# x1 statistics one tile further ahead, and the last FFN product in two column ranges, in a gated two-block kernel

## The chip, the core and the metric

The kernel runs on one core of a Trainium2 chip. The metric is the device time of one execution in microseconds (us); lower is better. Engines are named as in the profile: PE (TensorE, matmuls; PEld its weight loads), DVE (VectorE), ACT (ScalarE), POOL (GpSimd) and SP.

## The reference

1024 tokens (4 × 256) of width 256 go through two gated residual blocks. Block 1 is an expert FFN with the context tensor in place of all three weights, one of four experts by token id. Block 2 is a linear layer with a low-rank addition, one of eight experts by the largest router logit:

```
x = x + tanh(g_xattn) * expert_ffn(layernorm(x), token_ids, ctx, ctx, ctx)
base  = layernorm(x) @ W_base.T + b_base
e     = argmax(softmax(layernorm(x) @ router_W.T))
delta = (layernorm(x) @ A[e].T) @ Bw[e].T
x = x + tanh(g_ffn) * (base + 2 * delta)
```

## The kernel before

All work goes by tiles of 128 tokens; there are T = 8. The tokens are sorted by expert, so a tile is gathered row by row and its result is scattered row by row to the output. Every engine has its own program, written out in the order in which it issues; semaphores join them. A loop over `ITERATIONS` (i) runs on PE, DVE and ACT. Block 1 works in 11 passes (i = 0 to 10, and two iterations to drain). The second half begins at i = `FFN_AT`, with j = i − `FFN_AT` as its counter, and does block 2 for tile t as follows.

- PE turns x1, the result of block 1 (`turn_x1`, L594, two 128 × 128 transposes into `ps_x1T` or `ps_aT`). ACT copies it rounded into `x1T_hi` (`x1_upper`, L479); DVE takes the rest into `x1T_lo` (`x1_lower`, L883).
- PE multiplies (`ffn_product`, L685): six matmuls (two halves of the width; hi·hi, hi·lo and lo·hi in each) of 392 columns, which are 256 columns of base, 128 of the low-rank A of all experts and 8 logits, into one of four banks (`ps_second`: `ps_ffn0`, `ps_ffn1`, `ps_xT`, `ps_h`).
- DVE finds the largest logit and its index (L910, L918) and keeps the columns of that expert as `hm` (`keep_expert`, L925). PE turns `hm` (`turn_hm`, L627, into `ps_hmT`), ACT and DVE split it into `hmT_hi` (L479) and `hmT_lo` (L883), and PE adds the delta to the base columns (`delta_product`, L692, three matmuls of 256 columns).
- ACT measures x1: `stats2` is one pass for the mean (L513) and one for the sum of squares (L516), each with a row that reads the accumulator; the second waits for the first, and a pair waits for the pair before it. DVE makes the variance (`variance2`, L914); POOL raises two tiles' variances to the power −1/2 (`rstd_second`, L404).
- DVE joins it all (`residual2`, L932: delta and base × `rstd2` + x1 and bias, which POOL added at L400), and POOL stores the tile (`store`, L408, an indirect DMA).

In iteration j, PE's order is `ffn_product(j-1)`, `turn_x1(j+1)`, `delta_product(j-3)`, `turn_hm(j-2)`. ACT's is `stats2(j)`, `hm_upper(j-2)`, `x1_upper(j+1)`. DVE's is `variance2(j-1)`, `top_logit(j-1)`, `top_expert(j-1)`, `residual2(j-3)`, `hm_lower(j-2)`, `keep_expert(j-1)`, `x1_lower(j+1)`. At j = 0, tiles 0 and 1 are turned and split ahead of the statistics. POOL adds the eight biases first, then alternates one power (two tiles) with two stores; store t comes two places behind the power of tile t.

The code as it was, around the places that change:

Of the kernel before, what the change touches and what calls it, by code (L numbers as in the profile page):

```python
# [25 lines left out]
P = 128  # L26
# [8 lines left out]
def build_block(nc, x, token_ids, ctx_w, g_xattn, g_ffn, w_base, b_base, router_w, lora_a, lora_b, out):  # L35
# [25 lines left out]
    RSTD_LATER = [(3, 5), (5, 7), (7, 8)]  # L61

    FFN_WEIGHTS_AT = 7
    STORES_BEHIND = 2

    WARM = {"start": 6, "ctx": 4, "x0": 8, "h0": 3}
    LOADED = 4
# [16 lines left out]
    with ExitStack() as stack:  # L84
        def sb(name, shape, dt=F32):
            return stack.enter_context(nc.sbuf_tensor(name, shape, dt))
# [17 lines left out]
        iota_part = sb("iota_part", [P, 1])  # L104
        token = sb("token", [P, C, 2])
        lora_expert = sb("lora_expert", [P, GR])
        minus_half = sb("minus_half", [P, 2])


        ids = sb("ids", [P, C], I32)  # L110
# [81 lines left out]
        ps_first = [ps_h, ps_hmT]  # L192

        ps_y_turns = [ps_y, ps_ffn[1]]

        def y_of(p):
            return ps_y_turns[p % 2][:, 0:D]
# [92 lines left out]
        def column(v, n):  # L290
            return v[:, n:n + 1]
# [11 lines left out]
        def a_tile(t):  # L303
            return 0 <= t < T
# [18 lines left out]
        def _(pool):  # L323
# [75 lines left out]
                pool.wait_ge(x1_done, passes_before_ffn(t))  # L399
                pool.tensor_tensor(res[:, t], xs[:, t], bias[:], ALU.add).then_inc(biased, 1)  # L400

            def rstd_second(t):
                pool.wait_ge(var2_done, t + 2)
                pool.tensor_tensor(rstd2[:, t:t + 2], var2[:, t:t + 2], minus_half[:], ALU.pow).then_inc(rstd2_done, 2)  # L404

            def store(t):
                pool.wait_ge(result_done, t + 1)
# [2 lines left out]

            for t in range(T):
                add_bias(t)
            for t in range(T):
                if t >= STORES_BEHIND:
                    store(t - STORES_BEHIND)
                if t % 2 == 0:
                    rstd_second(t)
            for t in range(T - STORES_BEHIND, T):
                store(t)
            pool.wait_ge(rows_out, 16 * T)  # L420

# [1 line left out]
        def _(sc):  # L423
# [75 lines left out]
                sc.activation(silu[:, p % 2], ps_first[p % 2][:, 0:D], ACT.Silu, scale=column(rstd1, COL[p])).then_inc(silu_done, 1)  # L499

            def hm_upper(t):
                upper(t, ps_hmT, P, hmT_hi[:, t % 2], hmT_done, hmT_hi_done, delta_done)

            def x1_upper(t):
                upper(t, ps_x1_turned[t % 2], D, two(x1T_hi, t), x1T_done, x1T_hi_done, ffn_done)
# [20 lines left out]
            for i in ITERATIONS:  # L526
                j = i - FFN_AT
                for t in TURN_IN.get(i - 1, ()):
                    x_upper(t)
                if a_pass(i):  # L530
                    silu_of(i)
                if i == 0:
                    x_upper(1)
                for t in CENTRE_IN.get(i, ()):
                    centre(t)
                if a_pass(i - 1):
                    upper(i - 1, ps_aT, D, two(aT_hi, i - 1), aT_done, aT_hi_done, y_done)
                if j == 0:
                    x1_upper(0)
                    x1_upper(1)  # L540
                if a_tile(j):
                    stats2(j)
                if a_tile(j - 2):
                    hm_upper(j - 2)
                if j >= 1 and a_tile(j + 1):
                    x1_upper(j + 1)
                for e in EXTRA_COPIED_IN.get(i, ()):
                    extra_x(e)
                if i < 4:
                    ffn_mean(i)  # L550
                if 0 <= i - FFN_WEIGHTS_AT < KC:
                    ffn_upper(i - FFN_WEIGHTS_AT)
                if i == FFN_WEIGHTS_AT + KC:
                    lora_b_upper()

        @block.tensor
        def _(pe):
# [62 lines left out]

            def turn_hm(t):
                pe.wait_ge(hm_done, t + 1)
                if t >= 1:
                    pe.wait_ge(hmT_lo_done, t)
                else:
                    pe.wait_ge(act_done, NP)
                pe.transpose(ps_hmT[:, 0:P], hm[:, t % 2], ident[:]).then_inc(hmT_done, 1)  # L627

            expert = {}

# [39 lines left out]
            def ffn_product(t):  # L670
                pe.wait_ge(x1T_lo_done, t + 1)
                if t == 0:
                    pe.wait_ge(ffn_lo_done, KC)
                    pe.wait_ge(lora_b_lo_done, 1)
                if t == 1:
                    pe.wait_ge(x1_done, NP)
                if t == 2:
                    pe.wait_ge(xT_lo_done, T)
                if t == 3:
                    pe.wait_ge(act_done, NP)  # L680
                if t >= NB:
                    pe.wait_ge(result_done, t - NB + 1)
                for k in range(KC):
                    for m, (v, w) in enumerate(passes(x1T_hi[:, t % 2, k], x1T_lo[:, t % 2, k], ffn_hi[:, k], ffn_lo[:, k])):
                        last = pe.matmul(ps_second[t % NB][:, 0:FW], v, w, start=(k == 0 and m == 0),  # L685
                                         stop=(k == KC - 1 and m == 2), skip_group_check=True)
                last.then_inc(ffn_done, 1)

            def delta_product(t):
                pe.wait_ge(hmT_lo_done, t + 1)  # L690
                for m, (v, w) in enumerate(passes(hmT_hi[:, t % 2], hmT_lo[:, t % 2], lora_b_hi[:], lora_b_lo[:])):
                    last = pe.matmul(ps_second[t % NB][:, 0:D], v, w, start=False, stop=(m == 2), skip_group_check=True)  # L692
                last.then_inc(delta_done, 1)

            def keep_warm(n):
# [34 lines left out]
            for i in ITERATIONS:  # L730
                j = i - FFN_AT
                if a_tile(j - 1):
                    ffn_product(j - 1)
                if j >= 1 and a_tile(j + 1):
                    turn_x1(j + 1)
                if a_pass(i):
                    first_product(i)
                if a_pass(i - 1):
                    turn_a(i - 1)
                if a_pass(i - 2):  # L740
                    second_product(i - 2)
                if LOADED + i < T:
                    load_expert(LOADED + i)
                if i == 0:
                    turn_x(1)
                for t in TURN_IN.get(i, ()):
                    turn_x(t)
                if j == 0:
                    turn_x1(0)
                    turn_x1(1)  # L750
                if a_tile(j - 3):
                    delta_product(j - 3)
                if a_tile(j - 2):
                    turn_hm(j - 2)
                if 0 <= i - FFN_WEIGHTS_AT < KC:
                    turn_ffn(i - FFN_WEIGHTS_AT)
                if i == FFN_WEIGHTS_AT + KC:
                    turn_lora_b()

        @block.vector  # L760
        def _(dve):
# [166 lines left out]
            def residual2(t):  # L928
                dve.wait_ge(delta_done, t + 1)
                dve.wait_ge(rstd2_done, t + 1)  # L930
                dve.wait_ge(biased, t + 1)
                dve.scalar_tensor_tensor(out=res[:, t], in0=ps_second[t % NB][:, 0:D], scalar=column(rstd2, t),  # L932
                                         in1=res[:, t], op0=ALU.mult, op1=ALU.add).then_inc(result_done, 1)

            def hm_lower(t):
                lower(t, ps_hmT, P, hmT_hi[:, t % 2], hmT_lo[:, t % 2], hmT_hi_done, hmT_lo_done, delta_done)

            def x1_lower(t):
                lower(t, ps_x1_turned[t % 2], D, two(x1T_hi, t), two(x1T_lo, t), x1T_hi_done, x1T_lo_done, ffn_done)
# [20 lines left out]
            for i in ITERATIONS:  # L960
                j = i - FFN_AT
                for t in TURN_IN.get(i - 1, ()):
                    x_lower(t)
                if a_tile(j - 1):
                    variance2(j - 1)
                    top_logit(j - 1)
                for t in CENTRE_IN.get(i, ()):
                    aggregate(t)
                if a_pass(i):
                    gate_h(i)  # L970
                if i == 0:
                    x_lower(1)
                for t in CENTRE_IN.get(i, ()):
                    add_eps(t)
                if a_tile(j - 1):
                    top_expert(j - 1)
                if a_pass(i - 1):
                    lower(i - 1, ps_aT, D, two(aT_hi, i - 1), two(aT_lo, i - 1), aT_hi_done, aT_lo_done, y_done)
                if a_tile(j - 3) and not a_pass(i - 2):
                    residual2(j - 3)  # L980
                if a_tile(j - 2):
                    hm_lower(j - 2)
                if a_tile(j - 1):
                    keep_expert(j - 1)
                if j >= 1 and a_tile(j + 1):
                    x1_lower(j + 1)
                if j == 0:
                    x1_lower(0)
                    x1_lower(1)
                if a_pass(i - 2):  # L990
                    residual1(i - 2)
                if a_tile(j - 3) and a_pass(i - 2):
                    residual2(j - 3)
                for t in MEASURE_IN.get(i, ()):
                    measure(t)
                if 0 <= i - FFN_WEIGHTS_AT < KC:
                    ffn_lower(i - FFN_WEIGHTS_AT)
                if i == FFN_WEIGHTS_AT + KC:
                    lora_b_lower()
                if i == EXTRA_AT - 1:  # L1000
                    for e in range(1, E):
                        extra_rstd(e)
# [24 lines left out]
```

## Time and profile before

| | us |
|---|---|
| median of 3 runs (65.92 to 66.08) | 66.02 |
| the profiled execution | 65.89 |
| its span, first to last instruction | 64.1 |
| PE busy | 50.3 (79%) |
| DVE busy | 43.3 (68%) |
| ACT busy | 37.0 (58%) |
| POOL busy | 35.5 (55%) |

Busy shares are means over the whole span. The second half, from about 41 us on, is the part that matters here; a row of the trace is one instruction with its start, its duration, its engine and line, and, in brackets, how long the engine idled before it and who released it. Where one row starts before the one before it has ended, the engine has begun the next instruction while the last one drains, so the distance between two starts is the cost of an instruction in a queue.

### The profile page before, as it was taken

How to read it: one execution, taken by the hardware profiler on the slowest of the kernel's cores; microseconds unless marked ns; L12 is line 12 of the kernel's file. 1: busy time of each engine (PE TensorE's matmuls, PEld its weight loads, DVE VectorE, ACT ScalarE, POOL GpSimd, SP SyncE). 2: the span in 40 equal slices, each digit the busy share in tenths (PEclk: the TensorE clock that was granted, in tenths of full speed). 3: DMA queues.
4: the chain of work that ended last, by engine and by line, in shares of the span. 5: the costliest groups of instructions: out<-in, count | busy, mean ns of one | idle time of the engine just before them, and what ended most of it. 6: DMA issues, size and time to landing. Idle time of an engine off the chain costs nothing.

```text
span 64.1 us, 1277 instructions
## 1 busy us (share of the span) xinstructions
PE 50.3 (79%) x333; PEld 40.6 (63%) x333; DVE 43.3 (68%) x170; ACT 37.0 (58%) x109; POOL 35.5 (55%) x65
## 2 busy tenths in 40 slices
PE   0996989776869998987999996859999999943000
PEld 0332754334758986966988995749999999832000
DVE  3049892489777987977487676556699999975000
ACT  5311776356797687579665662089998899220000
POOL 5902078888583701669910000299968878788600
PEclk9999999999999999999999999999999999998555
DMA  0469993533303100000000000000000222222220
GB/s 0 31 149 347 358 182 92 125 77 100 87 28 113 54 0 0 0 0 5 0 0 0 0 10 0 0 0 0 0 5 0 87 82 87 87 82 82 82 82 0
DMA packets 4951, 3.90 MB, mean 61 GB/s; under 512 B 2888, under 2 KB 4432, under 8 KB 4944
## 3 DMA queue, kind: packets, MB, share of 16 engines
q0 software_dynamic: 768, 2.10, 11.0%
q1 hardware_dynamic: 3888, 1.72, 10.7%
q8 instruction: 3, 0.05, 0.4%
q10 hardware_dynamic: 288, 0.00, 0.2%
q14 instruction: 4, 0.03, 0.2%
HBM read 2.77 MB, written 1.05 MB: 60 GB/s over the span
## 4 chain that ended last, share of the span: by engine, by line
PE 45%; DMA 13%; DVE 10%; issue 9%; POOL 8%; ACT 8%; SPq 1%; DVEq 0%; ACTq 0%
DMA ctx_nat<-in_ctx 7%; PE ps_ffn L685 7%; PE ps_h L648 6%; PE ps_y L648 6%; PE ps_hmT L648 6%; DMA xs<-in_x,row_of 5%; POOL out_x L408 5%; PE ps_aT L594 4%; PE ps_x1T L594 3%; ACT xc L484 2%; PE ps_ffn L648 2%; ACT silu L499 2%; PE ps_xT L685 2%; ACT aT_hi L479 2%; POOL xs L362 2%
## 5 line engine op out<-in xcount | busy, mean ns | idle before, releaser
L400 POOL TENSOR_TENSOR res<-xs,bias 128x256 f32<-128x256 f32 x8 | 5.6, 737 | 9.0 <-DVE xs L905 9.0
L362 POOL DMA_INDIRECT xs<-in_x,row_of x8 | 7.9, 992 | 3.7 <-issue 1.9
L408 POOL DMA_INDIRECT out_x<-res,row_of x8 | 8.1, 1010 | 2.9 <-DVE res L932 1.7
L698 PE MATMUL ps_ffn<-warm 128*128 128x512 bf16 x21 | 6.4, 452 | 1.5 <-DVE warm L773 1.5
L368 POOL TENSOR_TENSOR rstd<-var,minus_half 128x2 f32<-128x2 f32 (+1 forms) x5 | 3.3, 652 | 6.0 <-DVE var L872 6.0
L648 PE MATMUL ps_h<-ctx_hi,xT 128*128 (+1 forms) x24 | 5.9, 306 | 0.3 <-DVE xT L943 0.3
L883 DVE TENSOR_TENSOR aT_lo<-ps_aT,aT_hi 128x256 fp32r<-128x256 f32 x11 | 4.6, 421 | 1.8 <-ACT aT_hi L479 1.6
L648 PE MATMUL ps_hmT<-ctx_hi,xT 128*128 (+1 forms) x20 | 4.9, 306 | 0.4 <-ACT xT L470 0.4
L484 ACT ACTIVATE xc<-xs,mv 128x256 f32<-128x256 f32 x8 | 4.0, 504 | 1.8 <-DVE mv L868 1.6
L864 DVE BATCH_NORM_STATS2 stat<-xs 128x6 f32<-128x256 f32 x8 | 3.4, 420 | 2.1 <-DMA xs<-in_x,row_of 2.1
L479 ACT ACTIVATE aT_hi<-ps_aT 128x256 fp32r<-128x256 f32 x11 | 4.1, 373 | 1.2 <-PE ps_aT L594 1.2
L594 PE MATMUL ps_aT<-ident,act 128*128 128x128 f32 x22 | 4.2, 273 | 0.6 <-DVE aT_lo L883 0.6
L698 PEld LDWEIGHTS ps_ffn<-warm 128*128 128x128 bf16 x21 | 2.1, 110 | 3.9 <-DVE warm L773 1.5
L648 PEld LDWEIGHTS ps_h<-ctx_hi,xT 128*128 128x128 f32 x24 | 4.1, 188 | 0.8 <-issue 0.8
L499 ACT ACTIVATE silu<-ps_h,rstd 128x256 f32<-128x256 f32 x6 | 2.8, 475 | 2.7 <-PE ps_h L648 2.7
L516 ACT ACTIVATE stat_out<-xs,neg_mean 128x256 f32<-128x256 f32 x8 | 4.1, 510 | 0.3
L648 PE MATMUL ps_y<-ctx_hi,aT_hi 128*128 (+1 forms) x12 | 3.9, 323 | 0.2 <-DVE aT_lo L883 0.2
L648 PEld LDWEIGHTS ps_hmT<-ctx_hi,xT 128*128 128x128 f32 x20 | 3.4, 189 | 0.8 <-ACT xT L470 0.6
L479 ACT ACTIVATE hmT_hi<-ps_hmT 128x128 fp32r<-128x128 f32 x8 | 2.2, 275 | 3.0 <-PE ps_hmT L627 3.0
L889 DVE SCALAR_TENSOR_TENSOR act<-ps_h,rstd,silu 128x256 f32<-128x256 f32 x6 | 2.9, 483 | 1.3 <-ACT silu L499 1.3
L685 PE MATMUL ps_ffn<-ffn_hi,x1T_hi 128*128 128x392 f32 x8 | 3.1, 386 | 0.7 <-DVE x1T_lo L883 0.7
L499 ACT ACTIVATE silu<-ps_hmT,rstd 128x256 f32<-128x256 f32 x5 | 2.4, 474 | 2.2 <-PE ps_hmT L648 2.2
(191 smaller groups left out, 179.0 us busy)
## 6 DMA issues: line engine op xcount, KB each, us to landing
ctx_nat<-in_ctx SPq DMA_DIRECT2D x4, 256.0 KB, 4.9
ffn_nat<-in_L_ffn_W_base SPq DMA_DIRECT2D x1, 256.0 KB
ffn_nat<-in_L_ffn_A SPq DMA_DIRECT2D x1, 128.0 KB
bias_raw<-in_L_ffn_b_base SPq DMA_DIRECT2D x1, 128.0 KB, 5.0
lora_b_nat<-in_L_ffn_Bw SPq DMA_DIRECT2D x2, 64.0 KB, 4.6
xs<-in_x,row_of POOLq DMA_INDIRECT x8, 3.1
out_x<-res,row_of POOLq DMA_INDIRECT x8
ids<-in_itok_BxS SPq DMA_DIRECT2D x1, 4.0 KB, 2.7
```

What stands on the lines that cost most here:

```text
L362: pool.indirect_dma_start(xs[:, t, :], None, x_rows, bass.IndirectOffsetOnAxis(row_of[:, t:t + 1], 0)).then_inc(rows_in[t], 16)
L400: pool.tensor_tensor(res[:, t], xs[:, t], bias[:], ALU.add).then_inc(biased, 1)
L408: pool.indirect_dma_start(out_rows, bass.IndirectOffsetOnAxis(column(row_of, t), 0), res[:, t, :], None).then_inc(rows_out, 16)
L479: sc.activation(hi, ps[:, 0:n], ACT.Copy).then_inc(done, 1)
L484: sc.activation(xc[:, t], xs[:, t], ACT.Identity, bias=mv1[:, t, 0:1], scale=-1.0).then_inc(centred, 1)
L499: sc.activation(silu[:, p % 2], ps_first[p % 2][:, 0:D], ACT.Silu, scale=column(rstd1, COL[p])).then_inc(silu_done, 1)
L516: sc.activation(stat_out[:], xs[:, t], ACT.Square, bias=column(neg_mean2, t), accum_out=column(sumsq2, t)).then_inc(sumsq2_done, 1)
L594: last = pe.transpose(ps[:, k * P:(k + 1) * P], source[:, k * P:(k + 1) * P], ident[:])
L648: last = pe.matmul(ps, v, w, start=(k == 0 and m == 0), stop=(k == KC - 1 and m == 2))
L685: last = pe.matmul(ps_second[t % NB][:, 0:FW], v, w, start=(k == 0 and m == 0), stop=(k == KC - 1 and m == 2), skip_group_check=True)
L698: pe.matmul(ps_ffn[0][:], warm[:, 0:P], warm[:], start=True, stop=True)
L883: dve.tensor_tensor(lo, ps[:, 0:n], hi.bitcast(F32), ALU.subtract).then_inc(lo_done, 1)
```

## The change

Five edits, all in the second half:

- `stats2` of tile t moves from iteration t to iteration t−1 on ACT, where it stands ahead of `x1_upper(t)`; `variance2` moves on DVE likewise. At the start, tiles 0 and 1 are measured in iteration 0.
- The powers are taken for 3, 2 and 3 tiles: ahead of store 0, store 2 and store 4.
- The last tile's six products become twelve: first the 136 columns of A and logits, then the 256 of base, into a bank of their own (`ps_x1T`).
- The last tile's `hm` is turned into `ps_aT`, on PE ahead of the delta of tile 6.
- On DVE the last tile's `keep_expert` stands ahead of `hm_lower(6)`, and the residuals of tiles 5, 6 and 7 stand behind the `hm_lower` of their iteration.

```diff
+    RSTD2_BEFORE_STORE = {2: (3, 5), 4: (5, 8)}
+    LAST = T - 1
...
+        def ps_hmT_of(t):
+            return (ps_x1_turned[LAST % 2] if t == LAST else ps_hmT)[:, 0:P]
+
+        def ps_base_of(t):
+            return (ps_x1_turned[(LAST - 1) % 2] if t == LAST else ps_second[t % NB])
...
             for t in range(T):
                 add_bias(t)
+            rstd_second(0, 3)
             for t in range(T):
-                if t >= STORES_BEHIND:
-                    store(t - STORES_BEHIND)
-                if t % 2 == 0:
-                    rstd_second(t)
-            for t in range(T - STORES_BEHIND, T):
+                if t in RSTD2_BEFORE_STORE:
+                    rstd_second(*RSTD2_BEFORE_STORE[t])
                 store(t)
...
-                if a_tile(j):
-                    stats2(j)
+                if j == 0:
+                    stats2(0)
+                    stats2(1)
+                elif j > 0 and a_tile(j + 1):
+                    stats2(j + 1)
                 if a_tile(j - 2):
                     hm_upper(j - 2)
...
+                if t < LAST:
+                    columns(ps_second[t % NB], 0, FW).then_inc(ffn_done, 1)
+                else:
+                    columns(ps_second[t % NB], D, FW).then_inc(ffn_done, 1)
+                    columns(ps_base_of(t), 0, D)
...
+                if j - 2 == LAST:
+                    turn_hm(j - 2)
                 if a_tile(j - 3):
                     delta_product(j - 3)
-                if a_tile(j - 2):
+                if a_tile(j - 2) and j - 2 < LAST:
                     turn_hm(j - 2)
...
+                if j == 1:
+                    variance2(0)
                 if a_tile(j - 1):
-                    variance2(j - 1)
+                    if a_tile(j):
+                        variance2(j)
                     top_logit(j - 1)
...
-                if a_tile(j - 3) and not a_pass(i - 2):
+                if a_tile(j - 3) and not a_pass(i - 2) and j - 1 < LAST:
                     residual2(j - 3)
+                if j - 1 == LAST:
+                    keep_expert(j - 1)
                 if a_tile(j - 2):
                     hm_lower(j - 2)
-                if a_tile(j - 1):
+                if a_tile(j - 1) and j - 1 < LAST:
                     keep_expert(j - 1)
...
-                if a_tile(j - 3) and a_pass(i - 2):
+                if a_tile(j - 3) and (a_pass(i - 2) or j - 1 >= LAST):
                     residual2(j - 3)
```

What this moves, at three places. ACT, the first iterations of the second half, before; `x1T_hi` comes for tiles 0, 1 and then 2, `stat_out` is a pair of statistics:

```order
L479 ACTIVATE x1T_hi<-ps_x1T 128x256
L479 ACTIVATE x1T_hi<-ps_aT 128x256
L513 ACTIVATE stat_out,neg_mean<-xs 128x256
L516 ACTIVATE stat_out,sumsq<-xs,neg_mean 128x256
L513 ACTIVATE stat_out,neg_mean<-xs 128x256
L516 ACTIVATE stat_out,sumsq<-xs,neg_mean 128x256
L479 ACTIVATE x1T_hi<-ps_x1T 128x256
L513 ACTIVATE stat_out,neg_mean<-xs 128x256
```

ACT, the same place, now:

```order
L485 ACTIVATE x1T_hi<-ps_aT 128x256
L519 ACTIVATE stat_out,neg_mean<-xs 128x256
L522 ACTIVATE stat_out,sumsq<-xs,neg_mean 128x256
L519 ACTIVATE stat_out,neg_mean<-xs 128x256
L522 ACTIVATE stat_out,sumsq<-xs,neg_mean 128x256
L519 ACTIVATE stat_out,neg_mean<-xs 128x256
L522 ACTIVATE stat_out,sumsq<-xs,neg_mean 128x256
L485 ACTIVATE x1T_hi<-ps_x1T 128x256
```

Three pairs of statistics stand between the `x1T_hi` of tiles 1 and 2 where two stood.

DVE, its last rows, before; `ps_ffn1`, `ps_xT` and `ps_h` are the banks of tiles 5, 6 and 7:

```order
L914 TENSOR_SCALAR var2<-sumsq2 128x1
L910 MAX top8<-ps_h 128x8
L918 MAX_INDEX top_index<-top8,ps_h 128x8
L932 SCALAR_TENSOR_TENSOR res<-ps_ffn1,rstd2,res 128x256
L883 TENSOR_TENSOR hmT_lo<-ps_hmT,hmT_hi 128x128
L925 SCALAR_TENSOR_TENSOR hm<-lora_expert,top_index,ps_h 128x128
L932 SCALAR_TENSOR_TENSOR res<-ps_xT,rstd2,res 128x256
```

DVE, the same place, now:

```order
L931 MAX top8<-ps_h 128x8
L939 MAX_INDEX top_index<-top8,ps_h 128x8
L946 SCALAR_TENSOR_TENSOR hm<-lora_expert,top_index,ps_h 128x128
L904 TENSOR_TENSOR hmT_lo<-ps_hmT,hmT_hi 128x128
L953 SCALAR_TENSOR_TENSOR res<-ps_ffn1,rstd2,res 128x256
L904 TENSOR_TENSOR hmT_lo<-ps_aT,hmT_hi 128x128
L953 SCALAR_TENSOR_TENSOR res<-ps_xT,rstd2,res 128x256
```

`hm` of tile 7 has moved up by two rows, and the residual of tile 5 from ahead of `hmT_lo` of tile 6 to behind it.

PE, from the last of the tile 7 products to the turning of its `hm`, before:

```order
L685 MATMUL ps_h<-ffn_hi,x1T_lo 128x392
L692 MATMUL ps_ffn1<-lora_b_hi,hmT_hi 128x256
L692 MATMUL ps_ffn1<-lora_b_lo,hmT_hi 128x256
L692 MATMUL ps_ffn1<-lora_b_hi,hmT_lo 128x256
L627 MATMUL ps_hmT<-ident,hm 128x128
L692 MATMUL ps_xT<-lora_b_hi,hmT_hi 128x256
```

PE, the same place, now; the last 136-column product, and then the six of the base columns:

```order
L698 MATMUL ps_h<-ffn_hi,x1T_lo 128x136
L698 MATMUL ps_x1T<-ffn_hi,x1T_hi 128x256
L698 MATMUL ps_x1T<-ffn_lo,x1T_hi 128x256
L698 MATMUL ps_x1T<-ffn_hi,x1T_lo 128x256
L698 MATMUL ps_x1T<-ffn_hi,x1T_hi 128x256
L698 MATMUL ps_x1T<-ffn_lo,x1T_hi 128x256
L698 MATMUL ps_x1T<-ffn_hi,x1T_lo 128x256
L711 MATMUL ps_ffn1<-lora_b_hi,hmT_hi 128x256
L711 MATMUL ps_ffn1<-lora_b_lo,hmT_hi 128x256
L711 MATMUL ps_ffn1<-lora_b_hi,hmT_lo 128x256
L638 MATMUL ps_hmT<-ident,hm 128x128
L638 MATMUL ps_aT<-ident,hm 128x128
```

The base products of tile 7 now stand ahead of the delta of tile 5 and the turning of `hm` 6.

## Rows read from the trace of the kernel before

**Rows 1.** Chain of waits, one tile of the second half: start us, us, engine and line.

```profile
51.15 1.07 PE ps_ffn L685 x6
52.22 0.22 PE ps_aT L594 x2
52.44 0.36 PE ps_h L692 x3
52.80 0.12 PE ps_hmT L627
```

**Rows 2.** ACT in order of time: start us, us, engine line op out<-in [idle before].

```profile
42.44 0.42 ACT L513 ACTIVATE stat_out<-xs 128x256 f32<-128x256 f32 x1
...
43.68 0.42 ACT L513 ACTIVATE stat_out<-xs 128x256 f32<-128x256 f32 x1
...
44.64 0.19 ACT L516 ACTIVATION_READ_ACCUMULATOR stat_out<-xs,neg_mean 128x1 f32 x1
44.73 0.36 ACT L479 ACTIVATE x1T_hi<-ps_x1T 128x256 fp32r<-128x256 f32 x1
...
51.18 0.28 ACT L479 ACTIVATE hmT_hi<-ps_hmT 128x128 fp32r<-128x128 f32 x1 [0.17 <-PE ps_hmT L627]
...
56.02 0.28 ACT L479 ACTIVATE hmT_hi<-ps_hmT 128x128 fp32r<-128x128 f32 x1 [1.27 <-PE ps_hmT L627]
```

**Rows 3.** DVE in order of time, start of the second half.

```profile
44.17 0.18 DVE L910 MAX8 top<-ps_ffn 128x8 f32<-128x8 f32 x1 [0.40 <-PE ps_ffn L685]
...
44.66 0.35 DVE L925 SCALAR_TENSOR_TENSOR hm<-lora_expert,top_index,ps_ffn 128x128 f32<-128x128 f32 x1
...
45.12 0.42 DVE L883 TENSOR_TENSOR x1T_lo<-ps_x1T,x1T_hi 128x256 fp32r<-128x256 f32 x1
```

**Rows 4.** PE in order of time, start of the second half.

```profile
42.79 0.45 PE L685 MATMUL ps_ffn<-ffn_hi,x1T_hi 128*128 128x392 f32 x1 [0.71 <-DVE x1T_lo L883]
...
45.49 0.27 PE L627 MATMUL ps_hmT<-ident,hm 128*128 128x128 f32 x1
45.60 0.45 PE L685 MATMUL ps_xT<-ffn_hi,x1T_hi 128*128 128x392 f32 x1
45.89 0.34 PE L685 MATMUL ps_xT<-ffn_lo,x1T_hi 128*128 128x392 f32 x1
```

**Rows 5.** DVE in order of time, tail.

```profile
54.47 0.47 DVE L932 SCALAR_TENSOR_TENSOR res<-ps_ffn,rstd,res 128x256 f32<-128x256 f32 x1
...
55.30 0.15 DVE L914 TENSOR_SCALAR var<-sumsq 128x1 f32<-128x1 f32 x1
55.56 0.17 DVE L910 MAX8 top<-ps_h 128x8 f32<-128x8 f32 x1
...
55.93 0.47 DVE L932 SCALAR_TENSOR_TENSOR res<-ps_ffn,rstd,res 128x256 f32<-128x256 f32 x1
56.34 0.29 DVE L883 TENSOR_TENSOR hmT_lo<-ps_hmT,hmT_hi 128x128 fp32r<-128x128 f32 x1
56.54 0.34 DVE L925 SCALAR_TENSOR_TENSOR hm<-lora_expert,top_index,ps_h 128x128 f32<-128x128 f32 x1
```

**Rows 6.** POOL in order of time, tail.

```profile
46.73 0.74 POOL L404 TENSOR_TENSOR rstd<-var,minus_half 128x2 f32<-128x2 f32 x1
...
55.22 0.96 POOL L408 DMA_INDIRECT out_x<-res,row_of  x1 [0.44 <-DVE res L932]
56.20 0.72 POOL L404 TENSOR_TENSOR rstd<-var,minus_half 128x2 f32<-128x2 f32 x1
57.11 1.04 POOL L408 DMA_INDIRECT out_x<-res,row_of  x1 [0.20 <-issue]
58.45 0.96 POOL L408 DMA_INDIRECT out_x<-res,row_of  x1 [0.30 <-issue]
59.71 0.96 POOL L408 DMA_INDIRECT out_x<-res,row_of  x1 [0.30 <-issue]
```

**Rows 7.** Busy time by stretch: us, PE, PEld, DVE, ACT, POOL, granted clock, DMA, GB/s.

```profile
42.00:44.00 2.00, 1.29 (x8) 1.17 (x8) 1.30 (x4) 1.88 (x7) 2.00 (x4) 1.00 0.00 0
```

More of the change, by code:

```diff
@@ L63, in build_block @@
     FFN_WEIGHTS_AT = 7
-    STORES_BEHIND = 2
+    RSTD2_BEFORE_STORE = {2: (3, 5), 4: (5, 8)}
+    LAST = T - 1
     WARM = {"start": 6, "ctx": 4, "x0": 8, "h0": 3}
@@ L106, in build_block @@
         lora_expert = sb("lora_expert", [P, GR])
-        minus_half = sb("minus_half", [P, 2])
+        minus_half = sb("minus_half", [P, 3])
         ids = sb("ids", [P, C], I32)
@@ L400, in add_bias, with rstd_second @@
                 pool.tensor_tensor(res[:, t], xs[:, t], bias[:], ALU.add).then_inc(biased, 1)
-            def rstd_second(t):
-                pool.wait_ge(var2_done, t + 2)
-                pool.tensor_tensor(rstd2[:, t:t + 2], var2[:, t:t + 2], minus_half[:], ALU.pow).then_inc(rstd2_done, 2)
+            def rstd_second(t, end):
+                pool.wait_ge(var2_done, end)
+                pool.tensor_tensor(rstd2[:, t:end], var2[:, t:end], minus_half[:, 0:end - t], ALU.pow).then_inc(rstd2_done, end - t)
             def store(t):
@@ L501, in hm_upper @@
             def hm_upper(t):
-                upper(t, ps_hmT, P, hmT_hi[:, t % 2], hmT_done, hmT_hi_done, delta_done)
+                upper(t, ps_hmT_of(t), P, hmT_hi[:, t % 2], hmT_done, hmT_hi_done, delta_done)
             def x1_upper(t):
@@ L622, in turn_hm @@
                 pe.wait_ge(hm_done, t + 1)
-                if t >= 1:
+                if t == LAST:
+                    pe.wait_ge(x1T_lo_done, T)
+                elif t >= 1:
                     pe.wait_ge(hmT_lo_done, t)
@@ L626, in turn_hm @@
                     pe.wait_ge(act_done, NP)
-                pe.transpose(ps_hmT[:, 0:P], hm[:, t % 2], ident[:]).then_inc(hmT_done, 1)
+                pe.transpose(ps_hmT_of(t), hm[:, t % 2], ident[:]).then_inc(hmT_done, 1)
             expert = {}
@@ L682, in ffn_product, with columns @@
                     pe.wait_ge(result_done, t - NB + 1)
[L683 to L687, printed above, removed]
+                def columns(ps, lo, hi):
+                    for k in range(KC):
+                        for m, (v, w) in enumerate(passes(x1T_hi[:, t % 2, k], x1T_lo[:, t % 2, k],
+                                                          ffn_hi[:, k, lo:hi], ffn_lo[:, k, lo:hi])):
+                            last = pe.matmul(ps[:, lo:hi], v, w, start=(k == 0 and m == 0),
+                                             stop=(k == KC - 1 and m == 2), skip_group_check=True)
+                    return last
+                if t < LAST:
[3 more added lines that the diff above has]
+                    columns(ps_base_of(t), 0, D)
             def delta_product(t):
@@ L691, in delta_product @@
                 for m, (v, w) in enumerate(passes(hmT_hi[:, t % 2], hmT_lo[:, t % 2], lora_b_hi[:], lora_b_lo[:])):
-                    last = pe.matmul(ps_second[t % NB][:, 0:D], v, w, start=False, stop=(m == 2), skip_group_check=True)
+                    last = pe.matmul(ps_base_of(t)[:, 0:D], v, w, start=False, stop=(m == 2), skip_group_check=True)
                 last.then_inc(delta_done, 1)
@@ L931, in residual2 @@
                 dve.wait_ge(biased, t + 1)
-                dve.scalar_tensor_tensor(out=res[:, t], in0=ps_second[t % NB][:, 0:D], scalar=column(rstd2, t),
+                dve.scalar_tensor_tensor(out=res[:, t], in0=ps_base_of(t)[:, 0:D], scalar=column(rstd2, t),
                                          in1=res[:, t], op0=ALU.mult, op1=ALU.add).then_inc(result_done, 1)
             def hm_lower(t):
-                lower(t, ps_hmT, P, hmT_hi[:, t % 2], hmT_lo[:, t % 2], hmT_hi_done, hmT_lo_done, delta_done)
+                lower(t, ps_hmT_of(t), P, hmT_hi[:, t % 2], hmT_lo[:, t % 2], hmT_hi_done, hmT_lo_done, delta_done)
             def x1_lower(t):
```

## The prediction

> **What bounds the kernel now.** Read first the chain of waits, from the back: its last three microseconds are stores on GpSimd, one behind the other, and before 53 us it is TensorE without a gap. In it one tile of the second half costs TensorE 1.07 us for the six FFN products, 0.22 for the two turnings of x1, 0.36 for the three delta products and 0.11 to 0.12 for the turning of hm, together 1.76 us, and the next tile's products start where these end [rows 1]. So whatever delays one tile's FFN product delays all later ones: TensorE has nothing left to catch up with.
>
> Then read ScalarE's timeline at the start of the second half. The two statistics of a tile take 1.24 us when another pair follows (tile 0's starts at 42.44, tile 1's at 43.68) and 1.05 us when something else follows: x1T_hi of tile 2 starts at 44.73, 0.09 us behind the start of the last row of tile 1's pair [rows 2]. ScalarE does not idle there; it is the pair of tile 1 that x1T_hi of tile 2 waits for. DVE's x1T_lo of that tile follows at 45.12 [rows 3], and the FFN products of tile 2 start at 45.60 [rows 4], while TensorE's last piece of other work, the turning of hm of tile 0 (45.49 to 45.76), is still running. So there is no slack on either engine at that point. Later it is ScalarE that waits for TensorE, by 0.17 us at 51.18 [rows 2].
>
> At the end read DVE's timeline against GpSimd's. Tile 5's residual starts at 55.93, but its store only at 57.11, since the power of tiles 6 and 7 stands between it and store 4. After that the stores follow at 1.34 and 1.26 us, the last starting at 59.71 [rows 5, 6]. What comes behind the last store's start is 64.1 − 59.71 = 4.39 us, which I leave as it is.
>
> **The head: one more pair of statistics in front of x1T_hi of tile 2.** The change moves the pair of every tile t from iteration t to iteration t−1, where it stands ahead of x1T_hi of the same tile. In the steady state that only swaps one pair for another. In the first iteration there is no pair to swap: three pairs now stand ahead of x1T_hi of tile 2 instead of two. The third adds 1.24 us, so this row moves from 44.73 to 45.97, x1T_lo from 45.12 to 46.36, and the FFN products of tile 2 from 45.60 to 46.84. Nothing covers it: TensorE's other work would be over at 45.76. DVE's added wait (variance of tile 1 ahead of the top logit of tile 0) reaches to about 44.86 (44.64 + 0.19 and a hand-over) [rows 2]; queued behind it are the top logit, the index and hm of tile 0. From the start of the top logit to the end of hm are 0.84 us [rows 3], so hm is there at 45.8, and its turning, which stands ahead of tile 2's products in TensorE's queue and took 0.27 us, still ends before 46.84: this wait costs nothing. GpSimd's first power now waits for three tiles' variances; that of tile 2 comes right behind x1T_lo of tile 2, at about 46.8, some 0.1 us behind the row at 46.73 that it replaces [rows 6], and the residual that reads it waits for the late delta product anyway: nothing. The head therefore costs 1.24 us, and with 1.76 us of TensorE work per tile all of it arrives at tile 7.
>
> **The tail: two column ranges.** Before, tile 7's six products end at about 55.53, 0.03 us ahead of the top logit at 55.56 [rows 5], so they start at 54.46; after, at 55.70. The change cuts them into six of 136 columns and six of 256 columns. The 256-column delta products come 0.12 us apart (three in 0.36) [rows 1], so the second six take 0.70 us. No row shows such a product of 136 columns. Bounds: 392 columns come 0.18 us apart (six in 1.07) and 256 come 0.12 apart; a straight line through the two gives 0.06 for 136, six in 0.37 us. The transposes of 128 columns come 0.11 apart (two in 0.22) [rows 1], which gives 0.66 us. The largest distance between two neighbouring products in these rows is 0.29 us [rows 4], six in 1.74. I take 0.66 us, since the 128-column transposes are nearest in width and also load 128 columns of weights for every matmul.
>
> The Trainium skill, "TensorE: Matmul & The Clock Gate", section "LDWEIGHTS (loading the stationary operand)", says that a load takes its columns divided by 1.2 GHz, an estimate of 107 ns here; if loads set the pace, six products take 0.64 us and the sum stays. By its section "Wait — 56ns, not 53.3ns?" the columns alone would take 136 / 2.4 + 2.5, an estimate of 59 ns each, and the sum would be 0.3 us lower; the row with 0.11 us for 128 columns agrees with the first of the two.
>
> **The tail: who waits for the longer split product.** The first range lets the top logit of tile 7 start early, but DVE is only free for it where the variance of tile 7 stood (55.30), so it gains 0.26 us [rows 5]: 56.54. Its hm is ready 0.84 us later, at 57.38. But TensorE's queue now holds, ahead of the turning of hm 6, 0.66 + 0.70 us instead of 1.07: first range to 56.36, second to 57.06, delta of tile 5 (0.36) to 57.42, turning of hm 6 (0.11) to 57.53. ScalarE's hmT_hi of tile 6 starts at 57.56; DVE's hmT_lo came 0.32 us behind it before (56.02 and 56.34) [rows 2, 5], so 57.88. Now the edit that costs most: tile 5's residual, which stood ahead of hmT_lo of tile 6 (55.93 and 56.34), is queued behind it. It starts 0.20 us after it, as hm did (56.34, 56.54): 58.08. Its own delta is done at 57.42; it waits 0.6 us for nothing but its place in DVE's queue. Against 55.93 + 1.24 = 57.17 that is 0.91 us late.
>
> **The tail: the stores.** A store starts 0.75 us behind its residual's start (54.47 and 55.22) [rows 5, 6]. The last power now stands ahead of store 4, whose residual starts at 54.47 + 1.24 = 55.71; tile 7's variance, at 55.30, is ready for it, and power and store 4 are over by about 57.9. So store 5 waits for its residual alone: 58.83. Moving the power saves what it cost store 5 before, 57.11 − (55.93 + 0.75) = 0.43 us. Stores 6 and 7 follow at 1.26 us each: 60.09 and 61.35. Residuals 6 and 7 need to start only by 59.34 and 60.60 for that, and behind residual 5 stand just hmT_lo of tile 7 (0.29 us), three delta products (0.36) and the two residuals (0.47 each), so they are in time. The early hm of tile 7 thus gains nothing: GpSimd sets the end.
>
> **Sum.** 1.24 (head) + 0.91 (residual 5 behind hmT_lo) − 0.43 (no power ahead of store 5) − 0.08 (1.26 in place of 1.34 behind store 5) = +1.64 us. The profiled execution took 65.89 us, its span 64.1; the median of the runs is 66.02. So 67.53 for an execution like the profiled one, and 67.7 us against the median.
>
> **Rivals.** *Narrow products are dear.* The two ranges are six matmuls more; everything from hm 6 to store 7 hangs behind them, so the time is 67.66 − 0.66 + their length. If 136 columns take as long as 392 (1.07 us), 68.1; at 0.29 us each, 68.7. For it: no row shows such operands below 256 columns. Against it: the 128-column transposes. Chance 0.28.
>
> The Trainium skill, "FP8 and Floating Point Precision", section "TensorE Precision Notes", says that true FP32 takes four passes through the array. By the rows 392 columns take 0.18 us, which is one pass; if narrow ones fell back to four, an estimate of 4 × 136 / 2.4 = 227 ns each, the time would be 68.4.
>
> *TensorE catches up, and nothing changes.* If the 1.76 us per tile were set by the hand-over between engines and not by TensorE itself, tiles 3 to 7 could follow more closely and give the head back. It decides at a period of 1.51 us, 0.25 less over five tiles. Then the last store starts at 60.11, and with the cheap 0.37 us for the narrow six at 59.82: 66.1 us, no measurable change. Against it: the chain is TensorE end to end over four tiles [rows 1]. Chance 0.06, of which 0.02 on the faster side.
>
> *Only part of the head is paid.* If tiles 3 to 7 win back 0.1 to 0.2 us each, by the same mechanism, 0.5 to 1.0 us is given back: 66.7 to 67.2 us. Chance 0.06.
>
> *The clock falls.* From 45.7 to 46.84 TensorE now has only the turning of one hm. The 0.71 us idle ahead of 42.79 left the granted clock at 1.00, which is 2.4 GHz [rows 4, 7]. One tile at 1.2 GHz would cost up to 1.76 us more: 69.4. Chance 0.05.
>
> **How the numbers follow.** Forecast as summed, 67.2 to 67.9, chance 0.55: its low end is the 0.37 us for the narrow six (67.4) and 0.2 us for the distances that I took from single rows. With most of the first rival the range is 67.2 to 68.6. About 0.2% is what a measurement of this kernel can tell: slower 0.94, the same 0.04, faster 0.02.
>
> **What would show it.** In the profile after: three pairs of statistics ahead of the third x1T_hi, which starts near 45.97; TensorE idle ahead of tile 2's products, these at 46.84; later tiles still 1.76 us apart; the 136-column products 0.11 us apart; residual 5 behind hmT_lo at about 58.1; idle time on GpSimd before store 5, its releaser DVE, and the last store near 61.35. I am wrong if x1T_hi of tile 2 starts at 44.7 as before, if tiles come closer together than 1.7 us, or if GpSimd still has work when residual 5 ends.

## The result and the profile after

| | before, us | after, us |
|---|---|---|
| median of the runs | 66.03 (65.92 to 66.08) | 67.62 (67.53 to 67.96) |
| profiled execution | 65.89 | 67.55 |
| its span | 64.1 | 65.8 |

The ratio of the runs is 1.0256, 95% interval 1.0234 to 1.0278: slower by 1.6 us, where 67.7 us (67.2 to 68.6) was forecast. Here and below, a ratio leaves out executions more than 1.5% above the fastest of their kernel: one of seven of the tail alone, three of six with the head doubled. In the profiled execution after the change the second half begins 0.10 us later than in that of before (x1T_hi of tile 0 starts at 42.00, before at 41.90), from differences in the first half, which the change leaves alone. So a row of after is compared with a forecast time plus 0.10.

ACT in order of time, the kernel after, start of the second half; it answers to [rows 2]:

```profile
42.55 0.42 ACT L519 ACTIVATE stat_out<-xs 128x256 f32<-128x256 f32 x1
...
43.78 0.42 ACT L519 ACTIVATE stat_out<-xs 128x256 f32<-128x256 f32 x1
...
45.02 0.42 ACT L519 ACTIVATE stat_out<-xs 128x256 f32<-128x256 f32 x1
...
45.98 0.18 ACT L522 ACTIVATION_READ_ACCUMULATOR stat_out<-xs,neg_mean 128x1 f32 x1
46.07 0.36 ACT L485 ACTIVATE x1T_hi<-ps_x1T 128x256 fp32r<-128x256 f32 x1
```

Three pairs start 1.23 to 1.24 us apart, without a gap, and only then comes x1T_hi of tile 2, at 46.07 (forecast 45.97 + 0.10). What TensorE does meanwhile stands in its own timeline, which answers to [rows 4]:

```profile
45.37 0.38 PE L603 MATMUL ps_aT<-ident,xs 128*128 128x128 f32 x2
45.91 0.33 PE L638 MATMUL ps_hmT<-ident,hm 128*128 128x128 f32 x1 [0.16 <-DVE hm L946]
46.94 0.44 PE L698 MATMUL ps_xT<-ffn_hi,x1T_hi 128*128 128x392 f32 x1 [0.70 <-DVE x1T_lo L904]
```

It waits for the hm that DVE's new wait holds up (0.16 us, harmless) and then 0.70 us for x1T_lo; tile 2's products start at 46.94 instead of 45.60. The chain of waits shows that nothing of this comes back; it answers to [rows 1] (start us, us, engine and line):

```profile
48.95 1.07 PE ps_h L698 x6
...
50.71 1.07 PE ps_ffn L698 x6
...
52.48 1.07 PE ps_ffn L698 x6
...
54.23 1.08 PE ps_xT L698 x6
55.31 0.36 PE ps_ffn L711 x3
55.67 0.11 PE ps_hmT L638
55.78 0.62 PE ps_h L698 x6
56.41 0.75 PE ps_x1T L698 x6
57.16 0.36 PE ps_ffn L711 x3
57.52 0.12 PE ps_hmT L638
...
59.57 0.50 DVE res L953
...
60.20 0.96 POOL out_x L416
```

Tiles 3 to 6 start 1.75 to 1.77 us apart, as before, and tile 7's two ranges take 0.62 and 0.75 us. What the second range delays is the row at 57.52, the turning of hm 6. From there DVE's timeline goes on; it answers to [rows 5]:

```profile
57.11 0.35 DVE L946 SCALAR_TENSOR_TENSOR hm<-lora_expert,top_index,ps_h 128x128 f32<-128x128 f32 x1
57.97 0.29 DVE L904 TENSOR_TENSOR hmT_lo<-ps_hmT,hmT_hi 128x128 fp32r<-128x128 f32 x1 [0.51 <-ACT hmT_hi L485]
58.18 0.48 DVE L953 SCALAR_TENSOR_TENSOR res<-ps_ffn,rstd,res 128x256 f32<-128x256 f32 x1
58.57 0.28 DVE L904 TENSOR_TENSOR hmT_lo<-ps_aT,hmT_hi 128x128 fp32r<-128x128 f32 x1
58.97 0.48 DVE L953 SCALAR_TENSOR_TENSOR res<-ps_xT,rstd,res 128x256 f32<-128x256 f32 x1
59.57 0.48 DVE L953 SCALAR_TENSOR_TENSOR res<-ps_x1T,rstd,res 128x256 f32<-128x256 f32 x1
```

DVE stands idle for 0.51 us in front of hmT_lo of tile 6, while residual 5, whose delta ended at 57.52, waits in the queue behind it. GpSimd's timeline, which answers to [rows 6], shows what that does to the stores:

```profile
55.91 0.88 POOL L412 TENSOR_TENSOR rstd<-var,minus_half 128x3 f32<-128x3 f32 x1
56.99 1.04 POOL L416 DMA_INDIRECT out_x<-res,row_of  x1 [0.20 <-issue]
58.93 0.96 POOL L416 DMA_INDIRECT out_x<-res,row_of  x1 [0.90 <-DVE res L953]
60.20 0.96 POOL L416 DMA_INDIRECT out_x<-res,row_of  x1 [0.30 <-DVE res L953]
61.46 0.96 POOL L416 DMA_INDIRECT out_x<-res,row_of  x1 [0.30 <-issue]
```

The power now stands ahead of store 4, and GpSimd is idle for 0.90 us in front of store 5, which starts at 58.93. Then stores 6 and 7 follow 1.27 and 1.26 us apart.

There is a trap in the end of this chain of waits. It goes from the last residual (59.57) to the store at 60.20 and so makes the last tile's own chain the bound. But 60.20 is store 6, which waits for residual 6; that one had ended at 59.45, and the 0.30 us ahead of the store stand between any two stores that follow directly. Residual 7 ended at 60.05, 1.41 us ahead of its store at 61.46. The experiments below put two theories against each other. *Queue places:* the end is set by store 5 and the stores' pace, and store 5 by residual 5's place in DVE's queue; the head adds its 1.24 us to all. *The last tile's chain:* from its logits through hm and delta to residual 7.

### The profile page after: what moved, and what is told of

Read it like the earlier page. It is cut to its first block, busy times and chain, and to the rows that moved or that the text cites. A ratio compares the mean times of both kernels' runs of the same rounds, so it can differ in the third digit from the quotient of the medians.

```text
span 65.8 us, 1285 instructions
## 1 busy us (share of the span) xinstructions
PE 51.3 (78%) x337; PEld 41.2 (63%) x339; DVE 43.3 (66%) x170; ACT 37.1 (56%) x109; POOL 35.0 (53%) x64
## 4 chain that ended last, share of the span: by engine, by line
PE 44%; ACT 13%; DMA 12%; DVE 10%; issue 8%; POOL 5%; SPq 1%; DVEq 0%; ACTq 0%
DMA ctx_nat<-in_ctx 7%; PE ps_h L659 6%; DMA xs<-in_x,row_of 5%; PE ps_y L659 5%; PE ps_hmT L659 4%; PE ps_xT L698 4%; PE ps_ffn L698 3%; ACT xc L490 3%; PE ps_aT L603 3%; POOL out_x L416 3%; PE ps_h L698 3%; PE ps_x1T L603 2%; ACT stat_out L519 2%; DVE xs L926 2%; DVE stat L885 2%
## 5 line engine op out<-in xcount | busy, mean ns | idle before, releaser
L717 PE MATMUL ps_ffn<-warm 128*128 128x512 bf16 x21 | 6.9, 479 | 1.6 <-DVE warm L794 1.5
```

The source lines that it names most:

```text
L717: pe.matmul(ps_ffn[0][:], warm[:, 0:P], warm[:], start=True, stop=True)
```

## Experiments

**Head alone.** Statistics, variances and powers as changed, the last tile as before; of the diff above, only the pieces on `rstd_second`, `stats2` and `variance2` are there:

```diff
-                if a_tile(j):
-                    stats2(j)
+                if j == 0:
+                    stats2(0)
+                    stats2(1)
+                elif j > 0 and a_tile(j + 1):
+                    stats2(j + 1)
```

> Head alone: statistics and variances one tile ahead and powers for 3, 2 and 3 tiles as in the change, the last tile's work as before. Theory (queue places): x1T_hi of tile 2 is 1.24 us late, tile 7 too; residual 5 keeps its place, so residual 7 starts at 58.77 + 1.24 = 60.01 and the last store 0.75 us behind it at 60.76, later than the stores' own pace (57.92 + 2.52 = 60.44): +1.05 us on the kernel before, 67.1 us. Rival (TensorE catches up): under 66.5 us.

Measured: 67.12 us, ratio 1.0173 (1.0144 to 1.0202) against 66.01 us for the kernel before. So the head by itself costs 1.1 us. DVE and POOL in order of time, their last rows:

```profile
60.25 0.48 DVE L934 SCALAR_TENSOR_TENSOR res<-ps_h,rstd,res 128x256 f32<-128x256 f32 x1 [0.71 <-PE ps_h L694]
61.03 0.96 POOL L409 DMA_INDIRECT out_x<-res,row_of  x1 [0.30 <-DVE res L934]
```

The second half begins 0.20 us later in this execution than in that of before. Less that, residual 7 starts 1.28 us later (58.77 before), so TensorE caught up with nothing; the last store starts 1.12 us later (59.71 before). The difference is time that residual 7 had to spare: in the kernel before, it was ready for its store some 0.2 us before that store's place in GpSimd's queue came up (58.77 + 0.75 = 59.52, against 59.71). In the head alone, store 7 also comes directly behind store 6 (59.77), since the power, now ahead of store 4, holds all later stores up; the two limits fall together.

**Tail alone.** The pieces on the last tile are there, those on `rstd_second`, `stats2` and `variance2` not; some of the edit, against the kernel after:

```diff
-    RSTD2_BEFORE_STORE = {2: (3, 5), 4: (5, 8)}
+    STORES_BEHIND = 2
...
-                if j == 0:
-                    stats2(0)
-                    stats2(1)
-                elif j > 0 and a_tile(j + 1):
-                    stats2(j + 1)
+                if a_tile(j):
+                    stats2(j)
```

> Tail alone: two column ranges and the early hm of tile 7 with its orders, statistics and powers as before. Theory (queue places): residual 5 starts at 58.08 - 1.24 = 56.84, store 5 at 57.59, behind the power, stores 6 and 7 at 1.26 us each: last store 60.11, +0.40 us, 66.4 us. Rival (the last tile's own chain from its logits to its residual sets the end, as the chain of waits of the changed kernel reads): that chain is 0.5 us shorter, so 65.5 to 66.0 us.

Measured: 66.49 us, ratio 1.0065 (1.0041 to 1.009). The tail, which shortens the last tile's own chain, makes the kernel slower by 0.5 us. That speaks against the second theory. Head and tail alone add up to the whole (1.1 + 0.5).

**Residual 5 in its old place.** The kernel after, with

```diff
                 if j - 1 == LAST:
                     keep_expert(j - 1)
+                    residual2(j - 3)
...
-                if a_tile(j - 3) and (a_pass(i - 2) or j - 1 >= LAST):
+                if a_tile(j - 3) and (a_pass(i - 2) or j - 1 > LAST):
```

> The changed kernel with one move undone: tile 5's residual stands ahead of hmT_lo of tile 6 again (behind hm of tile 7). Theory: it starts when its delta ends, at 57.55 instead of 58.18, store 5 at 58.30 and the last at 60.82: -0.64 us on the changed kernel, 67.0 us. Rival (last tile's own chain): no gain, 67.6 us.

Measured: 67.29 us, ratio 1.0202 (1.0171 to 1.0234): 0.33 us less than the changed kernel by the medians, where 0.64 was expected. One move of one DVE instruction gives it, so the place does cost time, but I had overstated it. DVE and PE in order of time:

```profile
57.60 0.48 DVE L953 SCALAR_TENSOR_TENSOR res<-ps_ffn,rstd,res 128x256 f32<-128x256 f32 x1
58.36 0.39 PE L711 MATMUL ps_xT<-lora_b_hi,hmT_hi 128*128 128x256 f32 x1 [0.47 <-DVE hmT_lo L904]
59.02 0.48 DVE L953 SCALAR_TENSOR_TENSOR res<-ps_xT,rstd,res 128x256 f32<-128x256 f32 x1 [0.49 <-PE ps_xT L711]
```

Residual 5 comes early, but residual 6 (59.02) waits for the delta of tile 6, and that waits for hmT_lo of tile 6, which hangs on the turning of hm 6 behind the longer split product, as before this move. POOL in order of time shows what is late next:

```profile
55.96 0.89 POOL L412 TENSOR_TENSOR rstd<-var,minus_half 128x3 f32<-128x3 f32 x1
57.04 1.04 POOL L416 DMA_INDIRECT out_x<-res,row_of  x1 [0.20 <-issue]
58.38 0.96 POOL L416 DMA_INDIRECT out_x<-res,row_of  x1 [0.30 <-DVE res L953]
59.78 0.96 POOL L416 DMA_INDIRECT out_x<-res,row_of  x1 [0.43 <-DVE res L953]
61.04 0.96 POOL L416 DMA_INDIRECT out_x<-res,row_of  x1 [0.30 <-issue]
```

Store 5 now comes directly behind store 4, which the power holds up, and store 6 waits 0.43 us, for residual 6 and no longer for store 5. By the rows the last store starts at 61.04, 0.42 us earlier than after the change (61.46), where 60.82 was expected; most of the 0.2 us that are missing are these two waits.

**One range.** The kernel after without the split:

```diff
-            return (ps_x1_turned[(LAST - 1) % 2] if t == LAST else ps_second[t % NB])
+            return (ps_second[t % NB])
...
-                if t < LAST:
-                    columns(ps_second[t % NB], 0, FW).then_inc(ffn_done, 1)
-                else:
-                    columns(ps_second[t % NB], D, FW).then_inc(ffn_done, 1)
-                    columns(ps_base_of(t), 0, D)
+                columns(ps_second[t % NB], 0, FW).then_inc(ffn_done, 1)
```

> The changed kernel with tile 7's product in one range of 392 columns, all else as changed. Theory: the turning of hm 6 comes 0.3 us earlier (1.07 us of products in place of 1.37), so residual 5, store 5 and the end do too: 67.3 us. Rival (last tile's own chain): its logits and hm come 0.25 us later and the end with them, 67.6 to 67.9 us.

Measured: 67.32 us, ratio 1.0196 (1.0171 to 1.0221), so the split costs 0.30 us, although it brings the last tile's logits forward. Residual 5 starts at 57.90, 0.28 us earlier than after the change.

**The early hm alone.** The kernel before with `hm` of tile 7 turned early, one range, residual 5 ahead of hmT_lo of tile 6; the main pieces, against the kernel before:

```diff
+                if j - 2 == LAST:
+                    turn_hm(j - 2)
                 if a_tile(j - 3):
                     delta_product(j - 3)
...
+                if j - 1 == LAST:
+                    keep_expert(j - 1)
+                    residual2(j - 3)
                 if a_tile(j - 2):
                     hm_lower(j - 2)
```

> The kernel before with the early hm of tile 7 alone: kept ahead of hmT_lo of tile 6 and turned ahead of the delta of tile 6, one column range, residual 5 still ahead of hmT_lo of tile 6, statistics and powers as before. Theory (stores set the end): residual 7 starts 0.66 us earlier, 58.11 in place of 58.77, but store 5 still waits for the power to 57.11 and stores 6 and 7 follow as before: no change, 66.0 us. Rival (the last tile's own chain sets the end): 0.5 us faster, 65.5 us.

Measured: 66.05 us, ratio 1.0001 (0.9977 to 1.0024). DVE in order of time, its last row in that kernel:

```profile
58.28 0.48 DVE L948 SCALAR_TENSOR_TENSOR res<-ps_h,rstd,res 128x256 f32<-128x256 f32 x1
```

And POOL in order of time:

```profile
56.35 0.72 POOL L412 TENSOR_TENSOR rstd<-var,minus_half 128x2 f32<-128x2 f32 x1
57.26 1.04 POOL L416 DMA_INDIRECT out_x<-res,row_of  x1 [0.20 <-issue]
58.61 0.96 POOL L416 DMA_INDIRECT out_x<-res,row_of  x1 [0.32 <-DVE res L948]
59.88 0.96 POOL L416 DMA_INDIRECT out_x<-res,row_of  x1 [0.30 <-issue]
```

Residual 7 ends at 58.76, and store 7 comes only 1.12 us later, in its place behind store 6. So in the kernel before the last tile's chain does not set the end: it is some 0.6 us shorter here, and the time is the same. For the changed kernel the same is read from its rows, where residual 7 ended 1.41 us ahead of its store; one range, which brings the logits of tile 7 0.29 us later there, ended earlier and not later. No run shortens that chain alone in it.

**The head doubled.** The kernel after with a fourth pair ahead of x1T_hi of tile 2:

```diff
-                elif j > 0 and a_tile(j + 1):
-                    stats2(j + 1)
+                elif j == 1:
+                    stats2(2)
+                    stats2(3)
+                elif j > 1 and a_tile(j + 2):
+                    stats2(j + 2)
```

> The changed kernel with the head's cost doubled: statistics two tiles ahead, so four pairs stand ahead of x1T_hi of tile 2. Theory (each pair ahead of it delays every later tile by its full 1.24 us): +1.24 us on the changed kernel, 68.9 us. Rival (tiles catch up, since ScalarE has 0.17 us to spare in each): at most half of it arrives, 67.9 to 68.3 us.

Measured: three executions at 68.86 to 68.95 us, as expected, and three at 70.44 to 70.82; ratio 1.0422 (1.0364 to 1.048). So the fourth pair costs its 1.24 us in full (68.9 against 67.62, 1.3 us). The other three show a second effect. The profile is of one of them (70.59 us); busy time by stretch, columns as in [rows 7]:

```profile
46.00:48.00 2.00, 0.42 (x2) 0.14 (x1) 0.20 (x1) 1.88 (x8) 1.23 (x2) 1.00 0.00 0
48.00:50.00 2.00, 1.48 (x5) 1.48 (x5) 1.57 (x8) 1.94 (x10) 0.88 (x1) 0.57 0.01 4
50.00:52.00 2.00, 2.00 (x10) 1.90 (x10) 0.68 (x6) 0.51 (x2) 0.00 (x0) 0.58 0.00 0
52.00:54.00 2.00, 2.00 (x15) 1.97 (x15) 1.92 (x9) 1.75 (x8) 1.11 (x1) 1.00 0.00 0
```

PE in order of time in the same execution:

```profile
46.26 0.33 PE L641 MATMUL ps_hmT<-ident,hm 128*128 128x128 f32 x1 [0.17 <-DVE hm L949]
48.52 0.70 PE L701 MATMUL ps_xT<-ffn_hi,x1T_hi 128*128 128x392 f32 x1 [1.94 <-DVE x1T_lo L907]
49.02 0.53 PE L701 MATMUL ps_xT<-ffn_lo,x1T_hi 128*128 128x392 f32 x1
49.34 0.53 PE L701 MATMUL ps_xT<-ffn_hi,x1T_lo 128*128 128x392 f32 x1
```

TensorE idles for 1.94 us, and behind it the granted clock is near one half, which is its 1.2 GHz level: from the second on, tile 2's products of 392 columns are 0.32 to 0.33 us apart, not 0.18. Tiles 2 and 3 start 3.22 us apart (48.52 and 51.74), against 1.77 in the changed kernel. The other two long executions were not traced; their mean granted clock over the whole span, 0.953 and 0.955, lies near that of the profiled one (0.950) and below that of the three short ones (0.980 to 0.981).

**The idle time filled.** The same kernel with eight matmuls on constants there:

```diff
+                if j - 1 == 2:
+                    for _ in range(8):
+                        pe.matmul(ps_y[:], warm[:, 0:P], warm[:], start=True, stop=True)
                 if a_tile(j - 1):
                     ffn_product(j - 1)
```

> The kernel with two more pairs of statistics ahead (68.9 us in half of its executions and 70.4 to 70.8 in the others, in which the granted clock was 0.57 for some 4 us behind 2.2 us of almost idle TensorE), with eight matmuls on constants (512 columns each) put into that idle time ahead of tile 2's products. Theory (the idle time lets the clock fall): every execution at 68.9 us, granted clock 1.00 throughout the second half. Rival (the slower executions come from elsewhere): still about half of them near 70.5 us.

Measured: six executions at 68.92 to 69.34 us, ratio 1.0444 (1.0416 to 1.0472), and a granted clock of 1.00 from 46 to 52 us in the profiled one. The slow products are gone from its trace, and tiles 2 and 3 start 1.79 us apart (48.34 and 50.13). The pairs stay as dear as they are: from x1T_hi of tile 0 (42.16) to tile 2's products are 6.18 us, against 4.94 in the changed kernel, so the fourth pair adds 1.24 us. That the filled gap is the reason is likely but not fully shown: the six executions with it ran on another chip than the six without it, and six are few. In the changed kernel itself the idle time is a third of that (0.70 us), and the clock stays at 1.00; its busy time by stretch, columns as in [rows 7]:

```profile
46.00:48.00 2.00, 1.30 (x7) 1.11 (x8) 1.15 (x7) 1.97 (x10) 1.75 (x3) 1.00 0.00 0
```

**No power ahead of the last stores.** The kernel before, with the root of tiles 6 and 7 on ScalarE and the reciprocal on DVE:

```diff
-                if t % 2 == 0:
+                if t % 2 == 0 and t < T - 2:
                     rstd_second(t)
...
+                if i == NP:
+                    sc.preload_act_table_set("sqrt_and_others")
...
+                if j == T:
+                    sc.wait_ge(var2_done, T)
+                    sc.activation(std_last[:], var2[:, T - 2:T], ACT.Sqrt).then_inc(std_last_done, 1)
...
+                dve.reciprocal(rstd2[:, T - 2:T], std_last[:]).then_inc(rstd2_last, 1)
```

> The kernel before without GpSimd's last power: ScalarE takes the root for tiles 6 and 7 (its table loaded in the 1.75 us of idle ahead of x1T_hi of tile 0), DVE the reciprocal in idle time. Theory (the power stands in the stores' queue): store 5 starts at 56.68, store 6 at 58.09, store 7 at 59.52, where residual 7 allows it: -0.2 us, 65.8 us. Rival (stores have other limits): no change, 66.0 us.

Measured: 65.92 us against 66.04 for the kernel before, ratio 0.9972 (0.9949 to 0.9995): 0.1 us where 0.2 was expected, only just clear of no change. The rows are clearer. This second half begins 0.19 us later than that of before; less that, store 5 starts 0.40 us earlier (56.90, before 57.11), so the power did stand in the stores' way, and the last store (59.76, behind 0.47 us of idle) then waits for residual 7, as expected.

**The split in idle time.** As the last one, with tile 7's product in two ranges again and the base columns behind the turning of hm 6:

```diff
+                ffn_columns(ps_second[t % NB], t, D if t == LAST else 0, FW).then_inc(ffn_done, 1)
...
+                if j - 1 == LAST:
+                    ffn_columns(ps_base_of(LAST), LAST, 0, D)
```

> As b_sqrt, and the last tile's product in two ranges with the base columns put where TensorE idled, behind the turning of hm 6 and ahead of the delta of tile 6; DVE's order as before. Theory (the split pays only where its longer part fills idle time): residuals 5, 6 and 7 start 0.21 us earlier each (55.72, 57.13, 58.56), the last store at 59.31: -0.4 us on the kernel before, 65.6 us. Rival (the split costs 0.3 us wherever it stands): no better than b_sqrt, 65.8 us or more.

Measured: 65.73 us, ratio 0.9946 (0.9923 to 0.9969), 0.3 us faster than the kernel before and 0.2 us faster than the last one. The split that costs 0.3 us ahead of the delta of tile 5 costs nothing in a gap that TensorE has anyway, and then the early logits pay: residuals 5, 6 and 7 start 0.12 to 0.13 us earlier than in the last kernel. It fell 0.1 us short of the forecast: the delta of tile 5 starts at 55.37, 0.06 us behind the end of its hmT_lo on DVE (55.03 + 0.28), and not directly behind the narrow products. That it waits for this hmT_lo is read from the times; its row names no releaser.

```profile
54.98 0.28 PE L701 MATMUL ps_h<-ffn_hi,x1T_lo 128*128 128x136 f32 x1
55.37 0.39 PE L708 MATMUL ps_ffn<-lora_b_hi,hmT_hi 128*128 128x256 f32 x1
```

## Why the prediction was right, and where it was not exact

- **Head, 1.24 us.** x1T_hi of tile 2 at 46.07 and its products at 46.94, both 0.10 us above the forecast times, as the later start of that half explains; the tiles stay 1.76 us apart. Head alone (residual 7 is 1.28 us later) and the filled gap (1.24 us for a fourth pair) confirm the price.
- **GpSimd's first power**, put at 46.8, started at 47.09: 0.2 us later than forecast. It waited for the variance of tile 2, which ended at 46.94. It cost nothing, because store 0 waits for its residual in any case.
- **The narrow products**, put at 0.66 and 0.70 us, took 0.62 and 0.75; the sum, on which the forecast rests, is 1.37 against 1.36. That it is so close is luck, since the two errors cancel. The products of 136 columns come 0.11 us apart, like the transposes that the bound was taken from; PE in order of time, the kernel after:

```profile
55.80 0.28 PE L698 MATMUL ps_h<-ffn_hi,x1T_lo 128*128 128x136 f32 x1
55.91 0.27 PE L698 MATMUL ps_h<-ffn_hi,x1T_hi 128*128 128x136 f32 x1
```

  The Trainium skill, "TensorE: Matmul & The Clock Gate", section "LDWEIGHTS (loading the stationary operand)", gives the time of a load as its columns divided by 1.2 GHz, an estimate of 107 ns for 128 columns. The trace agrees with it in the pace, as the loads of these products start 0.11 us apart; the row of one load lasts 0.19 us. By the four passes of the Trainium skill's "FP8 and Floating Point Precision", section "TensorE Precision Notes", the first six would take an estimate of 1.36 us. The 0.62 us measured do not show them at this width.
- **Residual 5 behind hmT_lo of tile 6**: forecast 58.08 + 0.10, measured 58.18; store 5 forecast 58.83 + 0.10, measured 58.93; last store 61.35 + 0.10, measured 61.46. The times are right, but the forecast puts too much on one edit. It calls this place the edit that costs most, at 0.91 us. The move by itself brings back only 0.3 to 0.4, since residual 6 hangs on the same late hmT_lo; undoing the split by itself brings back 0.3, and the whole tail is worth 0.5 (67.62 against 67.12 for the head alone).
- **The sum.** The forecast has 1.24 us for the head and 0.91 − 0.43 − 0.08 = 0.40 for the tail; each built alone, they cost 1.1 and 0.5. The rows of the changed kernel follow the forecast step by step, but its terms are not the prices of the edits by themselves: the head alone is cheaper by the 0.2 us that residual 7 had to spare. Of the terms, 0.43 has a run near it, the kernel without the last power, where store 5 came 0.40 us earlier.
- **The rivals.** That TensorE catches up, in whole or in part, fell with the tiles' starts (1.75 to 1.77 us apart) and with the head doubled; dear narrow products fell with the 1.37 us. The falling clock did not happen in the changed kernel, but it was a rival rightly kept: with one more pair three of six executions were 1.5 to 1.9 us longer, and the one of them that was traced shows it.

## What to carry to other kernels

Work that is moved one iteration ahead has to go somewhere in the first iteration: count what stands in front of the first thing that the busiest engine needs, since an engine without slack does not win that time back; here tile 7's products still started 1.25 us late (54.19 before, 55.54 after, less 0.10). Splitting a product to bring a part of its result forward paid here only where the longer total filled time in which the engine idled; ahead of work that others wait for it cost 0.3 us, so look at what is queued behind it. And an instruction whose input is ready early loses its lead if it is queued behind one that waits: the residual behind hmT_lo here.

## What was not expected of the hardware

An idle time of TensorE may cost more than itself. Behind 1.94 us of idle, with a single transpose shortly ahead of it, the granted clock was 0.57 to 0.58 from 48 to 52 us in the profiled execution. Tiles 2 and 3 started 1.43 us further apart than with the gap filled (3.22 and 1.79 us), which is most of the 1.7 us that this execution took longer. None of six executions was long with eight matmuls on constants in the gap.

Behind 0.70 us of idle in the changed kernel the granted clock stayed at 1.00, but that is no safe length. The profiled execution of the tail alone took 67.70 us, the other six 66.33 to 66.61, and its clock fell in the first half, which the change leaves alone; busy time by stretch, columns as in [rows 7]:

```profile
18.00:20.00 2.00, 1.89 (x9) 1.20 (x8) 1.02 (x5) 1.41 (x5) 1.69 (x2) 0.50 0.13 41
```

TensorE had idled for 0.98 us ahead of 16.66 there. In the profiled executions before and after the change it idled for 0.87 us at that place, and the clock stayed at 1.00. What decides between the two is not shown.
